# Whole 32-bit probabilities and values in an attention block, two heads in the column halves of the array

## The chip, the cores and the metric

The kernel runs on one NeuronCore of a Trainium2 chip. Its engines work side by side: TensorE (PE, with its weight loads shown apart as PEld), VectorE (DVE), ScalarE (ACT), GpSimd (POOL) and SyncE (SP), which here issues every DMA. The metric is the device time of one execution in microseconds (us), as a median of several runs.

## The reference

The input is `x`, 32 batches of 256 rows of 512 numbers, and one 256x256 adjacency matrix per batch. Everything is float32. Cut to what matters:

```python
h = relu(layernorm(x))
q, k, v = lin(h, q_w), lin(h, k_w), lin(h, v_w)           # 512 -> 512, with biases
edges = ln(attn(q, k, v, mask=adj.T) + h)                  # 8 heads of 64
nodes = ln(h + attn(lin(h), lin(edges), lin(edges), mask=adj))
out = x + ln(nodes + lin(gelu(lin(nodes, w1)), w2))        # 512 -> 2048 -> 512
# attn, of each head: softmax(where(mask > 0, q @ k.T * scale, -inf)) @ v
```

So each batch has two attentions of eight heads. The change is in the last product of an attention, the probabilities times the values.

## The kernel before, in words

**Split products.** Nearly every matrix product is made of operands split into two parts: `hi`, the number rounded to the type float32r, which TensorE multiplies in one pass, and `lo`, the rest, also float32r. A product is then the sum of hi x hi, hi x lo and lo x hi, three matmuls into one PSUM tile (lines L853 to L855 of the projections, L922 of the scores). ACT writes the `hi` part out of PSUM, DVE subtracts it from the PSUM tile and so writes `lo`.

**Order of the work.** Each engine has its own program, written out in full for the attention part, and engines wait for each other by semaphores only. The attention part is a row of 64 halves; a half is one attention of one batch, and after the first two they take turns: the second attention (`att` 2, nodes) of batch k, then the first (`att` 1, edges) of batch k+2. A half has two quads of four heads, a quad two pairs of heads. For each quad TensorE does, in `half`: the scores of two pairs (`scores`, L922, two heads at once in the two row halves of the array), pieces of the next side's projections (`side_pieces`, place 0), the transposes of the quad's probabilities (`transpose_probs`, L940) and of the finished heads of the quad before (`transpose_heads_halves`, L350), more side pieces (place 1), the weighted values of the first pair (`weigh_values`), place 2 of the side pieces, which the first quad of a half has and the second has not, and the weighted values of the second pair. Then the next quad's scores follow. The side pieces are there to keep TensorE busy while the softmax runs elsewhere: DVE takes masked maxima of the scores (`maxima`, L1210), ACT exponentials and their sums (`exps`, L1072), TensorE transposes them into the same PSUM banks `quad_ps`, ACT writes their hi part to SBUF (`probs_hi`, L1080), and DVE the lo part (`probs_lo`, L1216).

**The weighted values.** `v_both` holds for each head 128 columns: the hi part of its 64 value columns and the lo part beside it, the order of the two swapped from one head of a pair to the other. It is the stationary operand, so one matmul makes 128 rows of output: 64 from v hi and 64 from v lo. Each head and each of the two blocks j of 128 keys takes two matmuls (L960 with the probabilities' hi part, L961 with their lo part), so a pair has eight, of 128x256 outputs. The two 64-row groups still have to be added: ACT copies the group of each head that lies on the other partitions (`heads_across`, L316), DVE adds (`heads_sum`, L326) into `heads_t`. Then TensorE transposes these rows in the next quad, and DVE scales them by the inverse sums (`head_rows`, L362).

**After it.** `row_moments` and POOL finish the rows of a half. The rows of att 1 go out to memory, come back turned by blocks (`load_blocks`), and DVE turns each block (`turn_blocks`, L1247) at the end of the second quad of an att 2 half. The feed-forward part that follows (L1591 to L1610) has nothing of the change in it.

Of the kernel before, what the change touches and what calls it, by code (L numbers as in the profile page):

```python
# [12 lines left out]
P = 128  # L13
# [23 lines left out]
QUAD = 4  # L37
# [201 lines left out]
class Rows:  # L239
# [3 lines left out]
    def __init__(self, nc, ctx):  # L243
# [32 lines left out]
        self.heads_part, self.heads_t = sb("heads_part", [P, N]), [sb(f"heads_t{i}", [P, N]) for i in range(2)]  # L276
# [12 lines left out]
        self.s_heads_part = sem("heads_part_ready")  # L289
# [18 lines left out]
    def heads_across(self, act, h, p):  # L308


        pair = h.pos * PAIRS + p
        act.wait_ge(self.s_pv, h.head0 + 2 * p + 2)
        at_least(act, self.s_heads_t, pair)
        for a in range(2):
            own, other = slice(a * HD, (a + 1) * HD), slice((1 - a) * HD, (2 - a) * HD)
            last = act.activation(self.heads_part[own, :], self.heads_ps[p % 2][other, a * N:(a + 1) * N], ACT.Copy)  # L316
        last.then_inc(self.s_heads_part, 1)

    def heads_sum(self, dve, h, p):

        pair = h.pos * PAIRS + p
        dve.wait_ge(self.s_heads_part, pair + 1)
        at_least(dve, self.s_rows_ps, pair - 1)
        for a in range(2):
            own = slice(a * HD, (a + 1) * HD)
            last = dve.tensor_tensor(self.heads_t[p % 2][own, :], self.heads_ps[p % 2][own, a * N:(a + 1) * N],  # L326
                                     self.heads_part[own, :], ALU.add)
        last.then_inc(self.s_heads_t, 1)
# [98 lines left out]
def attention_part(nc, x, adj, adj_t, w, columns, bv1_row, bv2_row, peeled_rows, node_rows, ff_columns, feed, late):  # L427


    with ExitStack() as ctx:  # L430
# [34 lines left out]
        for i in range(2):  # L465
# [6 lines left out]
        v_both = {1: sb("v1", [P, NT, H, P], F32R),  # L472
                  2: place(NT, H * P).rearrange("p t (h n) -> p t h n", h=H)}
# [3 lines left out]
        shared = (nc.sbuf_base + 31) // 32 * 32  # L477
        probs = sb("probs", [P, QUAD, NT, N])
        assert nc.sbuf_base == shared + 4 * QUAD * NT * N
        probs_t_hi = sb("probs_t_hi", [P, QUAD, NT, N], F32R)  # L480

        probs_t_lo = nc.alloc_sbuf_tensor_at("probs_t_lo", [P, QUAD, NT, N], F32R, offset=shared)
# [48 lines left out]
        s_pt_hi = sem("probs_t_hi_ready")  # L531
        s_pt_lo = sem("probs_t_lo_ready")
# [18 lines left out]
        def v_parts(slot, t, lo):  # L551


            quarters = v_both[slot][:, t, :, :].rearrange("p h n -> p (h n)").rearrange("p (c x d) -> p c x d", x=4, d=HD)
            return quarters[:, :, 1:3, :] if lo else quarters[:, :, 0::3, :]
# [292 lines left out]
        def _(pe_eng):  # L848
# [8 lines left out]
            def side_piece(side, j, c):  # L857
# [3 lines left out]
                if j < 2:  # L861
                    if c == 0:
                        at_least(pe_eng, s_hi, side.first + 1 + j + 2 * side.late)
                        at_least(pe_eng, s_lo, side.first + 1 + j + 2 * side.late)
# [13 lines left out]
                if c == 0:  # L878
                    at_least(pe_eng, s_hi, m - 1)
                    at_least(pe_eng, s_lo, m - 1)  # L880
# [28 lines left out]
            def scores(h, p):  # L909

                if p == 0:
                    first = Side(h.att, h.batch, h.par).first
                    pe_eng.wait_ge(s_hi, first + 6)
                    pe_eng.wait_ge(s_lo, first + 6)
                if p % 2 == 0:
                    at_least(pe_eng, s_pt_lo, h.head0 + 2 * p)
# [30 lines left out]
            def weigh_values(h, p):  # L947
                if p == 0:
                    first = Side(h.att, h.batch, h.par).first
                    pe_eng.wait_ge(s_hi, first + GROUPS)  # L950
                    pe_eng.wait_ge(s_lo, first + GROUPS)
                at_least(pe_eng, s_rows, h.pos * PAIRS + p - 1)
                for a in range(2):
                    u = 2 * p + a
                    pe_eng.wait_ge(s_pt_hi, h.head0 + u + 1)
                    pe_eng.wait_ge(s_pt_lo, h.head0 + u + 1)
                    out = heads_ps[p % 2][:, a * N:(a + 1) * N]
                    for j in range(NT):
                        v = v_both[h.slot][:, j, u, :]
                        mm(out, v, probs_t_hi[:, u % QUAD, j, :], start=j == 0, stop=False)  # L960
                        last = mm(out, v, probs_t_lo[:, u % QUAD, j, :], start=False, stop=j == NT - 1)  # L961
                    last.then_inc(s_pv, 1)

            def bias_product(side, n):
# [5 lines left out]
                if n in WEIGHTS_MID:  # L970
                    pe_eng.wait_ge(s_columns, 16 * len(COLUMN_VECTORS))
                    pe_eng.wait_ge(s_lo, side.first + 3)
# [5 lines left out]
                else:  # L978
                    pe_eng.wait_ge(s_b_bcast, 1)
                    pe_eng.wait_ge(s_lo, side.first + 4)  # L980
# [64 lines left out]
        def _(act):  # L1045
            def project_hi(side, j):
# [30 lines left out]
            def probs_hi(h, u):  # L1077
                act.wait_ge(s_probs_t, h.head0 + u + 1)
                at_least(act, s_pv, h.head0 + u - u % QUAD)
                act.activation(probs_t_hi[:, u % QUAD, :, :].rearrange("p t n -> p (t n)"), quad_ps[u % QUAD][:, :],  # L1080
                               ACT.Copy).then_inc(s_pt_hi, 1)
# [56 lines left out]
            def half(h):  # L1138
                for q in range(QUADS):
                    if q == 0 and h.before is not None:  # L1140
                        late.heads_across(act, h.before, PAIRS - 1)
                    elif q:
                        late.heads_across(act, h, 2 * q - 1)
# [6 lines left out]
                    for u in range(q * QUAD, (q + 1) * QUAD):  # L1150
                        probs_hi(h, u)
# [5 lines left out]
                    late.heads_across(act, h, 2 * q)  # L1157
# [19 lines left out]
        def _(dve):  # L1177
            def project_lo(side, j):
                m, bank = side.first + j, proj_ps[j % 2]
                if j < 2:  # L1180
# [5 lines left out]
                    return  # L1186
                dve.wait_ge(s_hi, m + 1)
                if j < 6:
                    kind, pair0 = side.projection(j)
# [658 lines left out]
```

## Time and profile before

| what | value |
|---|---|
| median of 3 runs | 3310.95 us (3308.97 to 3313.49) |
| the profiled execution | 3302.87 us |
| its span, first to last instruction | 3301.1 us |
| granted TensorE clock, mean | 0.992 |
| attention part ends, feed-forward starts | about 1890 us into the span |
| PE busy | 3214.6 us (97%) |
| DVE / ACT / POOL busy | 2266.7 / 1507.4 / 1486.1 us |

The profiled execution is one of its own and lay 8 us below the median. Busy time of PE counts a matmul from its issue to the modelled end of its output, so consecutive matmuls overlap in it; how fast they follow each other is read from the starts in the timeline.

### The profile page before, as it was taken

The numbers are of one execution on the slowest core, as the hardware profiler recorded it, in microseconds if no ns is written. First come the engines' busy times: TensorE is split into PE (matmuls) and PEld (weight loads), VectorE is DVE, ScalarE is ACT, GpSimd is POOL, SyncE is SP. The second block draws the span as 40 slices with busy tenths as digits, with TensorE's granted clock in tenths as the row PEclk, the third lists the DMA queues.
The fourth block names the chain that finished last, engine by engine and source line by source line (L and its number), as shares of the span: only waits on it lengthen the run. The fifth ranks groups of instructions, "written<-read, shape, count | busy, mean of one in ns | idle before, by whom it ended". The sixth has DMA issues, their size and how long they took to land. (4 is left out here: it accounts for less than half of the span.)

```text
span 3301.1 us, 66534 instructions
## 1 busy us (share of the span) xinstructions
PE 3214.6 (97%) x24140; PEld 2821.5 (85%) x24140; DVE 2266.7 (69%) x5751; ACT 1507.4 (46%) x4141; POOL 1486.1 (45%) x1130
## 2 busy tenths in 40 slices
PE   7999999999999999999999799999999999999998
PEld 7898988989999889888999688888888888888886
DVE  6788888888888888888888754444444444444444
ACT  5666666676766666666766621111111111111111
POOL 1455555565555555565555333333333333333334
PEclk9999999999999999999999899999999999999999
DMA  3222223223323223223322241111111111111110
GB/s 123 60 73 75 75 75 81 71 75 80 76 72 77 69 74 81 72 75 79 77 72 69 77 141 51 52 52 51 51 51 51 51 40 35 40 46 41 51 52 26
DMA packets 521809, 217.82 MB, mean 66 GB/s; under 512 B 385472, under 2 KB 465344, under 8 KB 521536
## 3 DMA queue, kind: packets, MB, share of 16 engines
q1 hardware_dynamic: 521536, 214.24, 24.3%
q8 instruction: 164, 2.69, 0.3%
q14 instruction: 109, 0.89, 0.1%
HBM read 148.14 MB, written 66.06 MB: 65 GB/s over the span
## 5 line engine op out<-in xcount | busy, mean ns | idle before, releaser
L853 PE MATMUL proj_ps<-matrices 128*128 128x256 f32 (+1 forms) x2560 | 808.1, 316 | 8.5 <-DVE matrices L1184 4.1
L854 PE MATMUL proj_ps<-matrices 128*128 128x256 f32 (+1 forms) x2560 | 781.0, 305 | 0.0
L855 PE MATMUL proj_ps<-matrices 128*128 128x256 f32 (+1 forms) x2560 | 779.5, 304 | 0.0
L1650 ACT ACTIVATE hid<-hid_ps,b_c 128x512 f32<-128x512 f32 x256 | 176.6, 690 | 1157.7 <-PE hid_ps L1593 1157.7
L1691 DVE CAST hid_hi<-hid 128x512 fp32r<-128x512 f32 x256 | 156.3, 611 | 713.6 <-ACT hid L1650 713.6
L853 PEld LDWEIGHTS proj_ps<-matrices 128*128 128x128 f32 x2560 | 488.4, 191 | 51.2 <-issue 10.0
L1072 ACT ACTIVATE probs<-quad_ps,neg_max 128x256 f32<-128x256 f32 x1024 | 468.6, 484 | 87.2 <-DVE neg_max L1210 78.2
L855 PEld LDWEIGHTS proj_ps<-matrices 128*128 128x128 f32 x2560 | 489.2, 191 | 21.6
L854 PEld LDWEIGHTS proj_ps<-matrices 128*128 128x128 f32 x2560 | 489.4, 191 | 15.7
L1210 DVE CUSTOM_DVE_ANT_0 quad_ps<-quad_ps,mask 128x256 f32<-128x256 f32 x1024 | 402.0, 458 | 12.7 <-PE quad_ps L922 9.0
L1591 PE MATMUL hid_ps<-z_t_hi,matrices 128*128 128x512 f32 x1024 | 399.6, 390 | 3.2 <-PEq L430 2.6
L1593 PE MATMUL hid_ps<-z_t_hi,matrices 128*128 128x512 f32 x1024 | 399.3, 390 | 0.0
L1592 PE MATMUL hid_ps<-z_t_lo,matrices 128*128 128x512 f32 x1024 | 399.3, 390 | 0.0
L1608 PE MATMUL out_ps<-matrices,hid_hi 128*128 128x512 f32 x1024 | 398.4, 389 | 0.0
L1609 PE MATMUL out_ps<-matrices,hid_hi 128*128 128x512 f32 x1024 | 398.4, 389 | 0.0
L1610 PE MATMUL out_ps<-matrices,hid_lo 128*128 128x512 f32 x1024 | 398.4, 389 | 0.0
L1540 POOL TENSOR_TENSOR rstd<-var,neg_half 128x4 f32<-128x4 f32 x15 | 15.3, 1018 | 748.9 <-DVE var L1707 748.9
L1216 DVE TENSOR_TENSOR probs_t_lo<-quad_ps,probs_t_hi 128x512 fp32r<-128x512 f32 x512 | 338.5, 682 | 18.8 <-ACT probs_t_hi L1080 18.5
L316 ACT ACTIVATE heads_part<-heads_ps 64x256 f32<-64x256 f32 x512 | 193.6, 378 | 281.0 <-DVE heads_t L326 188.6
L1080 ACT ACTIVATE probs_t_hi<-quad_ps 128x512 fp32r<-128x512 f32 x512 | 264.6, 604 | 43.1 <-PE quad_ps L940 43.0
L397 POOL TENSOR_SCALAR rows<-rows,row_mv,row_rstd 128x512 f32<-128x512 f32 x128 | 265.5, 2083 | 6.7
L1693 DVE TENSOR_TENSOR hid_lo<-hid,hid_hi 128x512 fp32r<-128x512 f32 x256 | 254.0, 992 | 8.8
(139 smaller groups left out, 6553.8 us busy)
## 6 DMA issues: line engine op xcount, KB each, us to landing
pe<-x SPq DMA_DIRECT2D x32, 512.0 KB, 3.6
pe_rows<-pe SPq DMA_DIRECT2D x32, 512.0 KB, 2.8
pe_again<-pe_rows SPq DMA_DIRECT2D x32, 512.0 KB, 4.0
node_rows<-rows SPq DMA_DIRECT2D x64, 256.0 KB, 2.9
z_blocks<-node_rows SPq DMA_DIRECT2D x64, 256.0 KB, 4.2
z<-node_rows SPq DMA_DIRECT2D x16, 1024.0 KB, 6.8
xr<-x SPq DMA_DIRECT2D x16, 1024.0 KB, 8.5
out<-xr SPq DMA_DIRECT2D x64, 256.0 KB, 2.0
```

The source lines that it names most:

```text
L853: mm(out, stat_hi, mov_hi, start=first, stop=False)
L854: mm(out, stat_hi, mov_lo, start=False, stop=False)
L855: return mm(out, stat_lo, mov_hi, start=False, stop=last)
L1072: last = act.activation(probs[:, u % QUAD, t, :], quad_ps[u % QUAD][:, t * N:(t + 1) * N], ACT.Exp, bias=neg_max[:, u % QUAD, t:t + 1], sc ...
L1210: last = dve.tensor_tensor_reduce(s, s, mask[h.slot][:, t, :], -SCALE, 3e38, ALU.add, ALU.min, neg_max[:, u % QUAD, t:t + 1])
L1216: dve.tensor_tensor(probs_t_lo[:, u % QUAD, :, :].rearrange("p t n -> p (t n)"), quad_ps[u % QUAD][:, :], probs_t_hi[:, u % QUAD, :, :].re ...
L1591: mm(o, feed.w1(0, d, f), z_t_hi[:, d, :], start=d == 0, stop=False)
L1592: mm(o, feed.w1(0, d, f), z_t_lo[:, d, :], start=False, stop=False)
L1593: last = mm(o, feed.w1(1, d, f), z_t_hi[:, d, :], start=False, stop=d == DC - 1)
L1608: mm(o, hid_hi[f % 2][:, s], feed.w2(0, f), start=f == 0, stop=False)
L1609: mm(o, hid_hi[f % 2][:, s], feed.w2(1, f), start=False, stop=False)
L1610: last = mm(o, hid_lo[f % 2][:, s], feed.w2(0, f), start=False, stop=f == FT - 1)
```

## The change

The transposed probabilities are written out of PSUM once, as float32 (`probs_out`, ACT); `probs_lo` and the buffer `probs_t_lo` are gone. The values are written out of PSUM once, as float32, into `v_rows`; their lo part on DVE is gone. `weigh_values` multiplies float32 by float32. The stationary operand of a head is now 64 columns wide, and the two heads of a pair write to partitions 0 to 63 and 64 to 127 of the same columns of `heads_ps`: in the built program their matmuls have a tile of 128 rows by 64 columns at column 0 and column 64, where L960 and L961 had the whole 128x128 array. Both heads' sums are then complete in PSUM, so `heads_across` and `heads_sum` are replaced by one copy on ACT, `heads_out`. `head_rows` stands on DVE where `probs_lo` stood. Waits for lo parts that no longer exist are taken out, and `exps` waits for the transposes of the quad before instead of its weighted values. `low_parts` only counts the lo parts that are left.

```diff
-    def heads_across(self, act, h, p):
+    def heads_out(self, act, h, p):
         act.wait_ge(self.s_pv, h.head0 + 2 * p + 2)
-        at_least(act, self.s_heads_t, pair)
-        for a in range(2):
-            own, other = slice(a * HD, (a + 1) * HD), slice((1 - a) * HD, (2 - a) * HD)
-            last = act.activation(self.heads_part[own, :], self.heads_ps[p % 2][other, a * N:(a + 1) * N], ACT.Copy)
-        last.then_inc(self.s_heads_part, 1)
-    def heads_sum(self, dve, h, p):
...
+        at_least(act, self.s_rows_ps, pair - 1)
+        act.activation(self.heads_t[p % 2][:, :], self.heads_ps[p % 2][:, 0:N], ACT.Copy).then_inc(self.s_heads_t, 1)
...
             def weigh_values(h, p):
-                for a in range(2):
-                    u = 2 * p + a
-                    pe_eng.wait_ge(s_pt_hi, h.head0 + u + 1)
-                    pe_eng.wait_ge(s_pt_lo, h.head0 + u + 1)
-                    out = heads_ps[p % 2][:, a * N:(a + 1) * N]
-                    for j in range(NT):
-                        v = v_both[h.slot][:, j, u, :]
-                        mm(out, v, probs_t_hi[:, u % QUAD, j, :], start=j == 0, stop=False)
-                        last = mm(out, v, probs_t_lo[:, u % QUAD, j, :], start=False, stop=j == NT - 1)
-                    last.then_inc(s_pv, 1)
+                pe_eng.wait_ge(s_probs_out, h.head0 + 2 * p + 2)
+                for j in range(NT):
+                    for a in range(2):
+                        u = 2 * p + a
+                        last = mm(heads_ps[p % 2][a * HD:(a + 1) * HD, 0:N], v_rows[h.slot][:, j, u * HD:(u + 1) * HD],
+                                  probs_t[:, u % QUAD, j, :], start=j == 0, stop=j == NT - 1)
+                last.then_inc(s_pv, 2)
...
-                    act.activation(v_parts(side.slot, t, 0), bank[:, :].rearrange("p (c a d) -> p c a d", c=PAIRS, a=2),
-                                   ACT.Copy).then_inc(s_hi, 1)
+                    act.activation(v_rows[side.slot][:, t, :], bank[:, :], ACT.Copy).then_inc(s_hi, 1)
...
             def exps(h, u):
-                at_least(act, s_pv, h.head0 + u - u % QUAD)
+                at_least(act, s_probs_t, h.head0 + u - u % QUAD)
...
                     side_splits(h, q, 0)
-                    for u in range(q * QUAD, (q + 1) * QUAD):
-                        probs_lo(h, u)
-                        if u % QUAD < 2 and ended is not None:
-                            if u == QUAD and h.att == 2 and not h.is_last:
-                                dve.wait_ge(s_pe_again, (h.batch + 1) * 16)
-                            late.head_rows(dve, ended, (2 * q - 2 + u % QUAD) % PAIRS)
+                    if ended is not None:
+                        if q and h.att == 2 and not h.is_last:
+                            dve.wait_ge(s_pe_again, (h.batch + 1) * 16)
+                        for p in ((2 * q - 2) % PAIRS, (2 * q - 1) % PAIRS):
+                            late.head_rows(dve, ended, p)
                     side_splits(h, q, 1)
```

The built programs show what TensorE finds at the end of the first quad of an att 1 half before: the last projection of place 1, the first pair's weighted values, and the projection of place 2. Names end in buffer numbers; `proj_ps` is a projection's PSUM tile, `matrices` holds weights and their inputs.

```order
L855 MATMUL proj_ps1<-matrices 128x256
L960 MATMUL heads_ps0<-probs_t_hi,v1 128x256
L961 MATMUL heads_ps0<-probs_t_lo_62,v1 128x256
L960 MATMUL heads_ps0<-probs_t_hi,v1 128x256
L961 MATMUL heads_ps0<-probs_t_lo_62,v1 128x256
L960 MATMUL heads_ps0<-probs_t_hi,v1 128x256
L961 MATMUL heads_ps0<-probs_t_lo_62,v1 128x256
L960 MATMUL heads_ps0<-probs_t_hi,v1 128x256
L961 MATMUL heads_ps0<-probs_t_lo_62,v1 128x256
L853 MATMUL proj_ps0<-matrices 128x256
```

And with the change, at the same place of an att 2 half (x4 are four in a row: key block 0 of the two heads, then key block 1 of the two heads):

```order
L831 MATMUL proj_ps0<-matrices 128x256
L832 MATMUL proj_ps0<-matrices 128x256
L833 MATMUL proj_ps0<-matrices 128x256
L935 MATMUL heads_ps0<-probs_t,v2_62 64x256 x4
L831 MATMUL proj_ps0<-matrices 128x256
L832 MATMUL proj_ps0<-matrices 128x256
L833 MATMUL proj_ps0<-matrices 128x256
```

Eight matmuls of the whole array became four that write 64 partitions each, and they still stand between two projections that use the whole array. At the end of the second quad both pairs stand together, ahead of the next scores:

```order
L833 MATMUL proj_ps1<-matrices 128x512
L935 MATMUL heads_ps0<-probs_t,v2_62 64x256 x4
L935 MATMUL heads_ps1<-probs_t,v2_62 64x256 x4
L900 MATMUL quad_ps0<-k1_hi,q1_hi 128x256
L900 MATMUL quad_ps1<-k1_hi,q1_hi 128x256
```

On DVE, from the second quad's side splits of an att 1 half to the next half's maxima (ISA is the maximum instruction), before:

```order
L1194 SCALAR_TENSOR_TENSOR k_lo<-proj_ps,e2n_k_b_col,k_hi 128x256 x2
L1216 TENSOR_TENSOR probs_t_lo<-quad_ps,probs_t_hi 128x512
L362 TENSOR_TENSOR rows_49<-heads_ps,inv_sums 128x256
L1216 TENSOR_TENSOR probs_t_lo<-quad_ps,probs_t_hi 128x512
L362 TENSOR_TENSOR rows_49<-heads_ps,inv_sums 128x256
L1216 TENSOR_TENSOR probs_t_lo<-quad_ps,probs_t_hi 128x512 x2
L1199 TENSOR_TENSOR matrices<-proj_ps,matrices 128x4x128 x2
L326 TENSOR_TENSOR heads_t<-heads_ps,heads_part 64x256 x2
L1210 ISA quad_ps,neg_max<-quad_ps,mask 128x256
```

and with the change:

```order
L1212 STREAM_TRANSPOSE turned<-blocks 128x512
L1212 STREAM_TRANSPOSE blocks<-blocks 128x512
L1169 SCALAR_TENSOR_TENSOR k_lo<-proj_ps,e2n_k_b_col,k_hi 128x256 x2
L346 TENSOR_TENSOR rows_49<-heads_ps,inv_sums 128x256 x2
L1181 ISA quad_ps,neg_max<-quad_ps,mask 128x256
```

Everything between the scaled head rows and the maxima is gone from DVE there.

## Rows read from the trace of the kernel before

**Rows 1.** The page, busy time, share of the span and instructions of each engine.

```profile
PE 3214.6 (97%) x24140; PEld 2821.5 (85%) x24140; DVE 2266.7 (69%) x5751; ACT 1507.4 (46%) x4141; POOL 1486.1 (45%) x1130
```

**Rows 2.** Busy time in two stretches: attention, and feed-forward; then the granted clock.

```profile
300.00:1800.00 1500.00, 1471.71 (x14725) 1351.44 (x14725) 1288.57 (x3890) 1023.80 (x3098) 838.78 (x657) 1.00 0.30 75
1900.00:3280.00 1380.00, 1379.42 (x6086) 1142.09 (x6085) 661.34 (x961) 227.77 (x325) 477.18 (x333) 1.00 0.18 52
```

**Rows 3.** Waits: engine, line, releaser: us in total, times, longest.

```profile
ACT probs L1072 <- DVE neg_max L1210: 78.2, 66, 2.8
...
PE quad_ps L940 <- ACT probs L1072: 48.5, 98, 4.6
```

**Rows 4.** Timeline, end of an att 2 half: PE, then DVE (start, us).

```profile
882.89 0.39 PE L922 MATMUL quad_ps<-k_hi,q_hi 64*128 64x256 f32 x2
...
889.93 0.46 PE L940 MATMUL quad_ps<-ident,probs 64*128 64x64 f32 x8 [0.46 <-ACT probs L1072]
...
882.84 0.86 DVE L326 TENSOR_TENSOR heads_t<-heads_ps,heads_part 64x256 f32<-64x256 f32 x2 [0.43 <-ACT heads_part L316]
883.73 0.71 DVE L1247 STREAM_TRANSPOSE turned<-blocks 128x512 f32<-128x512 f32 x1
884.47 0.71 DVE L1247 STREAM_TRANSPOSE blocks<-blocks 128x512 f32<-128x512 f32 x1
885.21 0.43 DVE L1210 CUSTOM_DVE_ANT_0 quad_ps<-quad_ps,mask 128x256 f32<-128x256 f32 x1
```

**Rows 5.** Timeline of DVE, between the two quads of a half.

```profile
898.58 0.85 DVE L326 TENSOR_TENSOR heads_t<-heads_ps,heads_part 64x256 f32<-64x256 f32 x2
899.46 0.43 DVE L1210 CUSTOM_DVE_ANT_0 quad_ps<-quad_ps,mask 128x256 f32<-128x256 f32 x1
```

**Rows 6.** Groups on DVE and ACT, kept apart by shape: busy us, mean ns.

```profile
L1216 DVE TENSOR_TENSOR probs_t_lo<-quad_ps,probs_t_hi 128x512 fp32r<-128x512 f32 x512 | 338.5, 682 | 18.8 <-ACT probs_t_hi L1080 18.5
...
L326 DVE TENSOR_TENSOR heads_t<-heads_ps,heads_part 64x256 f32<-64x256 f32 x512 | 214.8, 419 | 34.0 <-ACT heads_part L316 30.5
...
L316 ACT ACTIVATE heads_part<-heads_ps 64x256 f32<-64x256 f32 x512 | 193.6, 378 | 281.0 <-DVE heads_t L326 188.6 <-PE heads_ps L961 86.1 <-PEq L430 3.3
...
L1061 ACT ACTIVATE k_hi<-proj_ps,e2n_k_b_col 128x256 fp32r<-128x256 f32 x128 | 54.9, 492 | 27.5 <-PE proj_ps L855 27.5
```

**Rows 7.** Timeline of PE: weighted values, scores, projections, in that order.

```profile
911.28 0.28 PE L960 MATMUL heads_ps<-probs_t_hi,v 128*128 128x256 f32 x1
911.40 0.28 PE L961 MATMUL heads_ps<-probs_t_lo,v 128*128 128x256 f32 x1
911.61 0.39 PE L922 MATMUL quad_ps<-k_hi,q_hi 64*128 64x256 f32 x2
911.84 0.28 PE L922 MATMUL quad_ps<-k_lo,q_hi 64*128 64x256 f32 x2
...
913.02 0.28 PE L922 MATMUL quad_ps<-k_hi,q_lo 64*128 64x256 f32 x2
913.23 0.39 PE L853 MATMUL proj_ps<-matrices 128*128 128x256 f32 x1
913.46 0.28 PE L854 MATMUL proj_ps<-matrices 128*128 128x256 f32 x1
```

**Rows 8.** Groups on PE: products of whole float32 operands, a bias at setup.

```profile
L983 PE MATMUL proj_ps<-pe_again,turned 128*128 128x512 f32 x4 | 3.6, 1055 | 0.0
...
L983 PE MATMUL proj_ps<-blocks,turned 128*128 128x512 f32 x4 | 1.9, 592 | 0.0
```

**Rows 9.** Timeline of the weight loads of those products; then that stretch's windows row.

```profile
94.84 0.19 PEld L983 LDWEIGHTS proj_ps<-blocks,turned 128*128 128x128 f32 x1 [0.38 <-issue]
95.27 0.19 PEld L983 LDWEIGHTS proj_ps<-blocks,turned 128*128 128x128 f32 x1 [0.24 <-issue]
95.70 0.19 PEld L983 LDWEIGHTS proj_ps<-blocks,turned 128*128 128x128 f32 x1 [0.24 <-issue]
...
94.80:96.60 1.80, 1.80 (x6) 0.80 (x5) 1.17 (x2) 0.00 (x0) 0.00 (x0) 1.00 0.00 0
```

More of the change, by code:

```diff
@@ L275, in __init__ @@
                    for i, n in enumerate(("q2_hi", "q2_lo", "k2_hi", "k2_lo"))]
-        self.heads_part, self.heads_t = sb("heads_part", [P, N]), [sb(f"heads_t{i}", [P, N]) for i in range(2)]
+        self.heads_t = [sb(f"heads_t{i}", [P, N]) for i in range(2)]
         self.ident = sb("ident", [P, P])
@@ L471, in attention_part @@
         edge_t_hi, edge_t_lo = place(DC, N), place(DC, N)
-        v_both = {1: sb("v1", [P, NT, H, P], F32R),
-                  2: place(NT, H * P).rearrange("p t (h n) -> p t h n", h=H)}
+        v_rows = {1: sb("v1", [P, NT, D]),
+                  2: nc.alloc_sbuf_tensor_at("v2", [P, NT, D], F32, offset=feed.base + 4 * taken[0])}
         pe = late.pe
@@ L863, in side_piece @@
                         at_least(pe_eng, s_hi, side.first + 1 + j + 2 * side.late)
-                        at_least(pe_eng, s_lo, side.first + 1 + j + 2 * side.late)
+                        at_least(pe_eng, s_lo, low_parts(side.first + 1 + j + 2 * side.late))
                     if c == 0 and j == 0:
@@ L971, in bias_product @@
                     pe_eng.wait_ge(s_columns, 16 * len(COLUMN_VECTORS))
-                    pe_eng.wait_ge(s_lo, side.first + 3)
+                    pe_eng.wait_ge(s_lo, low_parts(side.first + 3))
                     for o in range(DC):
@@ L979, in bias_product @@
                     pe_eng.wait_ge(s_b_bcast, 1)
-                    pe_eng.wait_ge(s_lo, side.first + 4)
+                    pe_eng.wait_ge(s_lo, low_parts(side.first + 4))
                     for c in range(CH):
@@ L1140, in half @@
                     if q == 0 and h.before is not None:
-                        late.heads_across(act, h.before, PAIRS - 1)
+                        late.heads_out(act, h.before, PAIRS - 1)
                     elif q:
-                        late.heads_across(act, h, 2 * q - 1)
+                        late.heads_out(act, h, 2 * q - 1)
                     if q == 0 and h.own_turn:
@@ L1156, in half @@
                         weight_hi(WEIGHTS_IN_QUADS[q])
-                    late.heads_across(act, h, 2 * q)
+                    late.heads_out(act, h, 2 * q)
                     side_splits(h, q, 2)
@@ L1330, in half @@
                     if ended is not None:
-                        late.heads_sum(dve, ended, (2 * q - 1) % PAIRS)
                         inverse_sums(ended, (q - 1) % QUADS)
@@ L1353, in half @@
                     side_splits(h, q, 2)
-                    late.heads_sum(dve, h, 2 * q)
                     if h.is_first:
@@ L1641, in setup @@
             def setup():
-                late.heads_across(act, last_rows, PAIRS - 1)
+                late.heads_out(act, last_rows, PAIRS - 1)
             def do_pass(r, par, i, last=False):
@@ L1677, in setup @@
             def setup():
-                late.heads_sum(dve, last_rows, PAIRS - 1)
+                pass
             def split(r, f):
```

66 lines of the change are left out of this document (21 added, 45 removed).

## The prediction

> **What bounds the kernel now.** The page comes first: TensorE is busy for 97% of the span and no other engine for 70% [rows 1]. The windows view splits that. In the feed-forward stretch TensorE has 1379 of 1380 us and the other engines are mostly idle, and the change touches nothing there; in the attention stretch it is short of the stretch by 28 us in 1500 [rows 2]. So time can come or go in two ways only: TensorE's own work in the attention halves, and the little that it waits there. The waits view says for whom it waits: the transposes of the probabilities wait for the exponentials, 48.5 us in all, 98 times in 128 quads; ahead of that ACT waits for DVE's maxima, 78.2 us [rows 3]. The timeline shows why. Scores start at 882.89, but the maxima at 885.21, 2.3 us later, since DVE does a heads sum and two block turns first, and the transposes then wait 0.46 us at 889.93 [rows 4]. Between the two quads of a half the maxima start right behind a heads sum of 0.85 us [rows 5]. DVE is late there, with two pieces of work that it does for the weighted values.
>
> **The change, part by part.** The sum is made for the 64 halves, against the profiled execution's 3302.87 us, whose span is 3301.1; that one lay 8 us below the median, so the difference is then put on the median of 3310.95.
>
> *What leaves DVE and ACT.* DVE loses 512 lo parts of the probabilities and 512 heads sums, 338.5 and 214.8 us [rows 6], and the lo parts of the values. None of that is on TensorE's path by itself; what counts is the 48.5 us above. Without the sum of 0.85 us the maxima between the quads of a half start when the scores are there. At the end of an att 2 half the block turns stay ahead of the maxima, but the sum ahead of them goes too, and it had itself waited 0.43 us for ACT [rows 4]. What could keep them late is the load of the blocks, which the turns wait for; its chain starts from the head rows, which now come two lo parts earlier. Bounds: 0 if the maxima stay as late, 48.5 if every such wait goes. I take 45, near the upper end, since the work that delays the maxima is removed and not moved. On ACT a copy of 128x256 takes the place of two of 64x256 (378 ns each); by its nearest row, 492 ns [rows 6], that is 0.26 us less a pair. ACT is not what TensorE waits for once the maxima are early, so this counts as nothing; without that cover it could be worth 0.26 us a pair at most, 67 us in all, which the wait of 48.5 already bounds.
>
> *TensorE's matmuls.* Now the eight matmuls of a pair follow each other every 0.12 us (911.28, 911.40) [rows 7]: 0.96 us a pair, 3.84 a half. Whole float32 products are in this trace too, a bias product at setup. The program issues four of them and the groups list eight matmuls, four from each of two weight tiles, so one product is two passes, each with a weight load of its own [rows 8]. At the full granted clock the loads of these passes follow each other every 0.43 us for 512 columns (94.84, 95.27, 95.70) [rows 9]. My estimate for 256 columns is half, 0.215 us: one step. A pair after the change is four products, eight passes.
>
> How many steps eight passes take depends on whether the two heads' halves of the array run at once. No row shows column halves. The nearest rows are the row halves of the scores: `x2` in the timeline is two matmuls that start together, and a pair of them takes the same 0.12 us as one [rows 7]. So halves can overlap; bounds are 4 steps (all overlap) and 8 (none). I take 5, because passes start in program order and the two of one head stand next to each other: head a first, head a second, head b first, head b second, then the same for the second block of keys. A head's second pass needs the half that its first still fills, and the other head's first stands behind it. So step 1 has one pass alone, steps 2 to 4 two each, step 5 the last one alone. Two pairs in a row, as in the second quad, share a step: 9. A half then has 5 + 5 + 9 = 19 steps, 4.085 us, against 3.84: +0.245, times 64: **+16 us**.
>
> The Trainium skill, "TensorE: Matmul & The Clock Gate", section "Measured speedup vs the span model", has packed tiles finish in one matmul's time plus some 4 ns for each further tile; by that a pair is 4 steps and the sum ends at -21 us (the first rival). The same page, "What overlaps and what doesn't", says that matmuls start and end in program order, which is what makes it 5 here. Rows of before agree with both only for row halves whose matmuls alternate.
>
> *Changes of the array's shape.* From the weighted values, which use the whole array, to the scores in row halves, the starts go 911.40, 911.61, 911.84 where 0.12 each would be usual: 0.20 us lost. Back to the whole array, 913.02, 913.23, 913.46: again 0.20 [rows 7]. The weighted values used to have the projections' shape. Now they have another, so the first quad gains three such changes (into the first pair, out to place 2, into the second pair) and the second quad one; the change ahead of the scores was there already. In 61 halves that is 4 each and in the three without place 2 two each: 250. Bounds are 0 (columns alone cost nothing) and 0.20; I take 0.20, the row of the only changes there are: **+50 us**.
>
> *Sum.* +16 + 50 - 45 = **+21 us**; 3324 beside the profiled 3303, and 3332 on the median.
>
> **The rivals.**
>
> *The halves pack perfectly (ends faster).* Four steps a pair: 16 x 0.215 = 3.44 us a half, -0.40, times 64 -26; with +50 and -45 the sum is -21: 3290. For it: row halves overlap at no visible cost. Against it: the two passes of one product stand together. It decides at a pair of 0.94 us, where the sum is zero.
>
> *The halves do not overlap.* Eight steps a pair, 32 a half, 6.88 us: +3.04, times 64 +195; sum +200: 3511. For it: both halves need all 128 rows, and the stream of probabilities is a different one for each, where row halves share the rows between them; no row shows two streams on the same rows.
>
> *Weight loads stay in the open.* After a change of shape the second matmul comes 0.23 us after the first where 0.12 is usual (911.61, 911.84) [rows 7], which I read as a load of 0.11 us that nothing hides. If each change from head a to head b shows such a load, half a step, a pair takes 6.5 steps and two in a row 12.5: 25.5 a half, 5.48 us, +1.64, times 64 +105; sum +110: 3421. Against it: in a bias product the next load starts with the matmul before it [rows 9]. The page named above says that loads overlap matmuls in flight only where the row group differs, and column halves share all row groups; the whole-array rows contradict it, and no row here tests it for column halves.
>
> *The exponentials stay late.* The block turns wait for memory, or the heads copy sits ahead of the exponentials on ACT, and the 48.5 us stay: +16 + 50 = +66: 3377. Against it: the sums that delay the maxima are gone.
>
> **How the numbers follow.** Forecast 0.42, perfect packing 0.20, no overlap 0.16, open loads 0.13, late exponentials 0.06, something not named 0.03. The forecast's own range goes from 0.10 us a change and the whole wait gone (16 + 25 - 48.5 = -8: 3303) to 0.20 and 35 us gained (+31: 3342). The range takes in all but no overlap and what isn't named: 3282 to 3425, which holds 0.81. A measurement of this kernel tells about 0.2% (7 us) from no change. Faster: nearly all of perfect packing and the low end of the forecast, 0.26. Same: 0.12. Slower: 0.62.
>
> **What would show it.** In the changed profile: starts of the weighted values' passes, with pairs 0.215 us apart that start together except at each end (5 steps); if all start in pairs, the first rival; if none does, the second; if pairs start 0.1 us apart, the third. Around them, gaps of about 0.2 us to the projections on either side. In the waits, the transposes' wait for exponentials near zero, and the maxima about 1 us after the scores' start in every quad. I am wrong if passes run at another speed than half of the bias product's, if a change into column halves costs much less or more than 0.20 us, or if DVE stays late for the block turns.

## The result, and the profile after

| what | before | after |
|---|---|---|
| median of four runs | 3310.69 us (3308.97 to 3313.49) | 3258.99 us (3258.11 to 3262.71) |
| ratio, with its 95% interval | 1 | 0.9843 (0.9829 to 0.9858) |
| the profiled execution, its span | 3302.87, 3301.1 us | 3259.02, 3257.2 us |

The kernel became 51.7 us faster. Forecast were 3332 us, within 3282 to 3425: the sign was wrong, and the range did not hold the time.

The page of the kernel after, busy time of each engine; TensorE has nearly as much as before, DVE a quarter less [rows 1]:

```profile
PE 3206.2 (98%) x24140; PEld 2688.6 (83%) x24140; DVE 1681.6 (52%) x4599; ACT 1410.5 (43%) x3885; POOL 1484.4 (46%) x1130
```

The windows view of the kernel after, in the same two parts as [rows 2] (the second begins earlier, since the attention part ends earlier): stretch, then busy time of PE, PEld, DVE, ACT, POOL, and the granted clock.

```profile
300.00:1800.00 1500.00, 1498.42 (x15035) 1270.38 (x15030) 823.03 (x2990) 968.01 (x2950) 850.37 (x667) 1.00 0.31 77
1860.00:3240.00 1380.00, 1379.26 (x6086) 1141.70 (x6085) 659.10 (x957) 227.00 (x324) 477.24 (x333) 1.00 0.19 50
```

In the attention stretch TensorE is now short of the stretch by 1.6 us, where it was short by 28 [rows 2]; the feed-forward part is as it was. So the stalls are gone, and what the change costs on TensorE is inside its busy time. The waits view of the kernel after says who waits now:

```profile
ACT probs L1046 <- DVE neg_max L1181: 197.1, 128, 3.2
DVE quad_ps L1181 <- PE quad_ps L900: 187.1, 106, 6.4
...
DVE turned L1212 <- DMA blocks<-edge_rows: 140.6, 30, 6.1
...
PE quad_ps L918 <- ACT probs L1046: 12.9, 11, 3.6
```

The transposes' wait fell from 48.5 us, 98 times, to 12.9 us, 11 times. DVE, which was late for the scores, now waits for them: 187.1 us. ACT waits longer for the maxima than before (197.1 against 78.2 us [rows 3]), and that costs nothing: it comes to them earlier. The timeline at the end of an att 2 half, the place of [rows 4], PE first:

```profile
864.76 1.03 PE L935 MATMUL heads_ps<-probs_t,v 128*64 128x256 f32 x8
865.72 0.39 PE L900 MATMUL quad_ps<-k_hi,q_hi 64*128 64x256 f32 x2
...
871.84 0.71 PE L918 MATMUL quad_ps<-ident,probs 64*128 64x64 f32 x16
```

```profile
864.93 0.71 DVE L1212 STREAM_TRANSPOSE turned<-blocks 128x512 f32<-128x512 f32 x1 [4.44 <-DMA blocks<-edge_rows]
865.67 0.71 DVE L1212 STREAM_TRANSPOSE blocks<-blocks 128x512 f32<-128x512 f32 x1
866.85 0.43 DVE L1181 CUSTOM_DVE_ANT_0 quad_ps<-quad_ps,mask 128x256 f32<-128x256 f32 x1 [0.47 <-PE quad_ps L900]
```

The maxima start 1.1 us after the scores (865.72 to 866.85), where it was 2.3 us, and all sixteen transposes run in one piece. The two block turns still stand ahead of the maxima; they now wait for memory, 4.44 us here, and end just early enough. That is the next thing to become late, as an experiment below shows.

The weighted values, and what stands around them, in PE's timeline of the kernel after:

```profile
903.90 0.28 PE L832 MATMUL proj_ps<-matrices 128*128 128x256 f32 x1
904.02 0.28 PE L833 MATMUL proj_ps<-matrices 128*128 128x256 f32 x1
904.23 1.08 PE L935 MATMUL heads_ps<-probs_t,v 128*64 128x256 f32 x8
905.24 0.39 PE L831 MATMUL proj_ps<-matrices 128*128 128x256 f32 x1
905.46 0.28 PE L832 MATMUL proj_ps<-matrices 128*128 128x256 f32 x1
```

The trace has two matmuls, the two passes, for each of a pair's four products, and the row of a pair puts the eight together. The windows view of that line alone counts the passes that are under way in a stretch (x), and the record of each start, in ns, gives the steps:

```profile
904.20:904.40 0.20, 0.17 (x2) 1.00 0.00 0
904.40:904.60 0.20, 0.20 (x4) 1.00 0.00 0
```

```
904226 904232   904492 904499   904708 904715   904924 904931
```

Two passes start 6 or 7 ns apart, four times: 266 ns for the first step, then 216 and 216. The step is the predicted 0.215 us, and there are four of them and not five. With the 0.21 us from the projection to the first pass (0.12 is usual) the way into the columns costs 0.09 + 0.05 = 0.14 us. The way out costs 0.20: 309 ns from the last start to the next projection, and another 0.22 to the second, where 0.216 and 0.12 are usual.

**Where the time went, by halves.** From one half's first score to the next's, halves of before alternated between 28.03 and 28.73 us (medians; the odd ones averaged 29.01). With the late starts of the transposes taken out a half was 27.66. After, nearly every half is 27.91. So TensorE's own work is up by 0.25 us a half, some +16 us in 64. The late starts are gone, but for 0.02 us: over the 56 halves in the middle, 28.52 us each on average, they were 0.86 us a half.

### The profile page after: what moved, and what is told of

It is laid out like the page before. It is cut to its first block and busy times, and to the rows that moved or that the text cites. A ratio compares the mean times of both kernels' runs of the same rounds, so it can differ in the third digit from the quotient of the medians.

```text
span 3257.2 us, 64550 instructions
## 1 busy us (share of the span) xinstructions
PE 3206.2 (98%) x24140; PEld 2688.6 (83%) x24140; DVE 1681.6 (52%) x4599; ACT 1410.5 (43%) x3885; POOL 1484.4 (46%) x1130
## 5 line engine op out<-in xcount | busy, mean ns | idle before, releaser
L1046 ACT ACTIVATE probs<-quad_ps,neg_max 128x256 f32<-128x256 f32 x1024 | 468.7, 483 | 197.1 <-DVE neg_max L1181 197.1
L1181 DVE CUSTOM_DVE_ANT_0 quad_ps<-quad_ps,mask 128x256 f32<-128x256 f32 x1024 | 397.5, 460 | 200.2 <-PE quad_ps L900 187.1
L1054 ACT ACTIVATE probs_t<-quad_ps 128x512 f32<-128x512 f32 x512 | 264.5, 604 | 95.1 <-PE quad_ps L918 95.0
L935 PE MATMUL heads_ps<-probs_t,v 128*64 128x256 f32 x2048 | 263.6, 389 | 1.5 <-DVE rows L346 1.5
L1553 PEld LDWEIGHTS hid_ps<-z_t_hi,matrices 128*128 128x128 f32 x1024 | 192.7, 188 | 47.0 <-issue 6.9
```

What stands on the lines that cost most here:

```text
L1046: last = act.activation(probs[:, u % QUAD, t, :], quad_ps[u % QUAD][:, t * N:(t + 1) * N], ACT.Exp, bias=neg_max[:, u % QUAD, t:t + 1], sc ...
L1181: last = dve.tensor_tensor_reduce(s, s, mask[h.slot][:, t, :], -SCALE, 3e38, ALU.add, ALU.min, neg_max[:, u % QUAD, t:t + 1])
L1553: mm(o, feed.w1(0, d, f), z_t_hi[:, d, :], start=d == 0, stop=False)
```

## The experiments

**1. The order of the two heads' products.** All four passes of head a come ahead of those of head b:

```diff
-                for j in range(NT):
-                    for a in range(2):
+                for a in range(2):
+                    for j in range(NT):
```

> The four products of a pair are issued head by head (a with both key blocks, then b) where the change alternates the heads. Theory A, each column half takes its next pass whenever it is free, whatever stands between in the program: eight passes still take 4 steps of 0.216 us, and the time stays at 3259 us within 7. Theory B, passes start in program order and pair up only because the two heads' products alternate: a's last and b's first overlap at best, 7 steps, +0.65 us for each of 256 pairs, +166 us, 3425.

Measured: 3262.32 us (3260.91 to 3263.58), ratio to before 0.986 (0.9842 to 0.9879); a steady half is 27.96 us. Starts of a pair, in ns:

```
906232 906245   906498 906512   906714 906728   906930 906944
```

Again four steps of two. The starts within a step are 13 or 14 ns apart and not 6 or 7; the price is 0.05 us a half. So the order in which the program lists the passes does not decide how many steps they take. The records do not say which head a pass belongs to; that each step holds one pass of either head is the reading that fits, and not something that a row shows.

**2. The same products on the whole array.** A pair's values are one stationary operand of 128 columns, each head's product makes 128 rows of which 64 are used, and nothing runs side by side. ACT copies each head's 64 rows, two copies a pair:

```diff
...
-                        last = mm(heads_ps[p % 2][a * HD:(a + 1) * HD, 0:N], v_rows[h.slot][:, j, u * HD:(u + 1) * HD],
-                                  probs_t[:, u % QUAD, j, :], start=j == 0, stop=j == NT - 1)
+                        out, v = heads_ps[p % 2][:, a * N:(a + 1) * N], v_rows[h.slot][:, j, 2 * p * HD:2 * (p + 1) * HD]
+                        last = mm(out, v, probs_t[:, u % QUAD, j, :], start=j == 0, stop=j == NT - 1)
```

> The same whole float32 products, but each head multiplies the 128 value columns of both heads on the whole array, and ACT copies each head's own 64 rows (two copies of 64x256). No column halves, so no pairing and no added change of shape. Theory A (halves pack, 0.864 us a pair, and the four changes of shape of a half cost 0.63 us): eight steps of 0.215 us, 1.72 us a pair, +219 us, less 39 us of shape changes: about 3439. If changes of shape cost nothing: 3478. If the gain were DVE's alone and the products hidden: 3259 or less.

Measured: 3432.65 us (3430.00 to 3433.44), ratio 1.0378 (1.0358 to 1.0397), and a steady half of 30.71. Eight steps a pair, 32 a half, are 6.91 us at 0.216, against 3.84 before: 27.66 + 3.07 = 30.73. So the step has the size that was taken, and the column halves do halve the steps.

**3. TensorE's old products in the new kernel.** Eight float32r matmuls a pair on the whole array, as before the change, each head's probabilities taken twice as there is no lo part. ACT makes two copies of 64x256 a pair; all else is the new kernel's:

```diff
...
+                        mm(out, v, probs_t[:, u % QUAD, j, :], start=j == 0, stop=False)
+                        last = mm(out, v, probs_t[:, u % QUAD, j, :], start=False, stop=j == NT - 1)
```

> TensorE has the work of before (eight float32r matmuls of the whole array a pair, both with the same probabilities, so that the low parts are left out and the result is not the reference's), DVE and ACT have the work of the change. Theory A, the gain is DVE's and TensorE's own part of the change costs 0.24 us a half: 15 us below the change, 3244. Rival, the gain needs TensorE's packing (25 us): 3284.

Measured: 3243.91 us (3242.46 to 3244.44), ratio 0.9807 (0.9788 to 0.9825), a steady half of 27.62. This splits the result: 3258.99 - 3243.91 = +15 us is what the new products cost TensorE, and the rest, 63 us against the kernel before in the same runs (3306.72), comes from the work that left DVE and from what waited for it. ACT is as busy in this kernel as before the change (1508.2 against 1507.4 us), so the 63 us are not owed to copies that ACT no longer makes.

**4. One way into and out of the columns less.** A piece of the projections moves from place 2 to place 1, so that both pairs of the first quad stand together; its split moves with it, and so ahead of the row moments on DVE:

```diff
-    ([(2, 0), (2, 1), (3, 0)], [(3, 1), (4, 0)], [(4, 1)]),
+    ([(2, 0), (2, 1), (3, 0)], [(3, 1), (4, 0), (4, 1)], []),
...
-SIDE_SPLITS = [([2], [3], [4]), ([5], [6, 7], [])]
+SIDE_SPLITS = [([2], [3, 4], []), ([5], [6, 7], [])]
```

> The change, with the projection piece of place 2 moved ahead of the first pair, so that the two pairs of the first quad stand together as in the second: two changes of the array's shape less in 61 halves (0.14 us into column halves and 0.20 us out). Theory A: 61 x 0.34 = 21 us less, 3238. Rival, changes of shape are only moved idle time: 3259 within 7. Rival, the split of that group now sits ahead of DVE's row moments and the waits for exponentials come back: over 3259.

Measured: 3343.07 us (3333.53 to 3346.87), ratio 1.011 (1.009 to 1.013). The halves tell two things. Even ones are 27.57 us, 0.34 less: the price of one way in and out, 0.14 + 0.20. Odd ones became 30.48. The waits of this kernel, then DVE's timeline at one such place:

```profile
DVE turned L1212 <- DMA blocks<-edge_rows: 236.2, 30, 9.3
...
PE quad_ps L918 <- ACT probs L1046: 78.2, 63, 3.6
```

```profile
902.49 0.71 DVE L1212 STREAM_TRANSPOSE turned<-blocks 128x512 f32<-128x512 f32 x1 [7.19 <-DMA blocks<-edge_rows]
903.24 0.71 DVE L1212 STREAM_TRANSPOSE blocks<-blocks 128x512 f32<-128x512 f32 x1
903.88 0.40 DVE L1181 CUSTOM_DVE_ANT_0 quad_ps<-quad_ps,mask 128x256 f32<-128x256 f32 x1
...
913.66 0.88 DVE L1169 SCALAR_TENSOR_TENSOR q_lo<-proj_ps,e2n_q_b_col,q_hi 128x256 fp32r<-128x256 f32 x2 [2.86 <-ACT q_hi L1036]
915.18 0.87 DVE L1169 SCALAR_TENSOR_TENSOR k_lo<-proj_ps,e2n_k_b_col,k_hi 128x256 fp32r<-128x256 f32 x2 [0.65 <-ACT k_hi L1036]
915.98 1.27 DVE L364 BATCH_NORM_STATS2 row_stats<-rows 128x6 f32<-128x512 f32 x2
```

The moments (L364) stand behind the second split, which waits for ACT. Behind them come the normalised rows, their way to memory and back, and the block turns, which now wait up to 9.3 us; the maxima stand behind the turns, and TensorE waits.

Part of the loss is TensorE's clock, as the windows view shows. In this profile 11 of the 28 odd halves in the middle have a stretch at the lower clock, granted 0.50 (1.2 GHz), behind TensorE's waits; in one of them TensorE had waited 0.93 us at 1196.86 and 1.36 us at 1198.69:

```profile
1199.40:1202.80 3.40, 3.40 (x30) 3.28 (x25) 1.63 (x4) 3.23 (x6) 1.67 (x2) 0.50 0.25 82
```

These 11 halves average 31.84 us, the other 17 odd ones 30.00; my estimate from that is some 20 of the 75 us by which this profile's span is longer than that of the kernel after. In the kernel after no half in the middle has such a stretch.

**5. The same, with the moments between the two splits.** DVE does the split of group 3, the row moments, then the split of group 4:

```diff
-                    for j in h.splits[q][place]:
+                    rest = h.splits[0][1][1:] if q == 0 else []
+                    for j in (h.splits[q][1][:1] if q == 0 and place == 1 else rest if q == 0 and place == 2 else
+                              h.splits[q][place]):
```

> The changed kernel with the pairs of head group 4 moved to stand behind the pairs of group 3 in the first quad, so that 32 column products follow one another and one way into and out of the columns is saved in each half; the moments of the ended rows stand on VectorE behind the split of group 3 and ahead of the split of group 4, so that no split of group 4 delays them.
> Theory A (each way into and out of the columns costs 0.14 + 0.20 us, and the block chain of the last run was late only because the moments stood behind a split): 61 x 0.34 = 21 us below the changed kernel, 3238 us, about 6 below the kernel with the old products; steady halves of 27.57 us, both kinds.
> Rival (the block chain is late for another reason, the split of group 4 ahead of the maxima itself): VectorE reaches the first maxima 1.3 us (one split) later than in the changed kernel, the transposes of the exponentials wait again, 3259 us or more.
> Rival 2 (the moments still land late because two splits instead of one stand ahead of the row statistics): halves of the first product stay above 28.5 us, 3290 us or more.

Measured: 3242.89 us (3240.39 to 3243.30), ratio 0.9798 (0.9785 to 0.9811). It is 16 us below the kernel after, where 21 were expected, and no slower than run 3, which leaves out the lo parts. PE's timeline has the two pairs in one row:

```profile
870.57 1.95 PE L935 MATMUL heads_ps<-probs_t,v 128*64 128x256 f32 x16
```

```profile
DVE turned L1212 <- DMA blocks<-edge_rows: 149.3, 30, 6.0
...
PE quad_ps L918 <- ACT probs L1046: 12.3, 8, 3.6
```

Most halves are 27.59 us, 0.32 less than in the kernel after. The odd ones average 27.71, a few of them up to 28.45, which is the missing part; what holds up those few was not followed. Both rivals fall: the block turns wait hardly longer than after the change (140.6 us).

**6. The kernel before once more.** It is run unchanged, to see how far its profiles differ.

> The kernel before, profiled once more. The profiled execution of before lay 8 us under its median. Theory A, its waits for exponentials differ from run to run by when the turned blocks land: the profile shows the same busy times and TensorE's wait before the transposes between 45 and 65 us, moving with the time. Rival: the wait stays at 48.5 and the 8 us lie in the feed-forward part or around the span.

Measured: 3308.73 us (3304.99 to 3311.71). This profile's span is 3308.0 us, 7 more than the one that the prediction stood on, and all of it lies in the attention part: its last half starts at 1869.2 us, where it was 1862.3. The transposes' wait, 53.2 us against 48.5, shows 4.7 of the 7:

```profile
PE quad_ps L940 <- ACT probs L1072: 53.2, 97, 4.6
```

**7. DVE's work given back as idle work.** DVE adds or subtracts a row that nobody reads, where it did the heads sums and the lo parts of the probabilities; TensorE's work is that of the kernel after.

```diff
+                        spare_sums()
...
+                    for u in range(q * QUAD, (q + 1) * QUAD):
+                        spare_lo(h, u)
...
+                    dve.wait_ge(late.s_heads_t, h.pos * PAIRS + 2 * q + 1)
+                    spare_sums()
```

> The change, with DVE given idle work of the same shapes, counts and places as the heads sums and the low parts of the probabilities that it lost (on unrelated numbers; the low parts of the values are left out). TensorE and ACT as in the change. Theory A, the gain is DVE's lateness: the waits for exponentials come back, about 45 to 60 us, 3304 to 3319, which is 15 us above before or a little under. Rival, DVE's load is beside the point and the gain is TensorE's: 3259.

Measured: 3372.82 us (3369.40 to 3373.88), ratio 1.0193 (1.0176 to 1.021). That is more than was taken away, and it isn't a test of it: an idle operation of 128x512 took 1038 ns where the lo part took 682, one of 64x256 took 596 where a sum took 419 [rows 6].

**8. Only the sums.** The idle sums alone:

> The same with only the idle work in place of the heads sums (0.85 us twice a quad), not that of the low parts. Theory A1, the sums just ahead of the maxima make them late: most of the waits come back, 30 to 50 us above the change, 3290 to 3309. Theory A2, it is the whole chain of DVE's quad, which the low parts fill: within 10 us of the change, 3259 to 3269.

Measured: 3287.85 us (3286.49 to 3289.82), ratio 0.9937 (0.9921 to 0.9954): 29 of the 67 us are lost again (51.7 gained and 15 paid make 67). Halves are 28.02 and 28.74 us. That looks like the kernel before, but TensorE's own work in them is 0.25 us longer: they lose 0.47 us a half, where the kernel before lost 0.86. The idle sums took 496 ns, a fifth too long.

**9. Idle work of fewer columns.** 320 columns in place of 512 and 176 in place of 256, against run 7:

```diff
-                spare_op(slice(0, P), D, ALU.subtract)
+                spare_op(slice(0, P), 320, ALU.subtract)
...
```

> The changed kernel with VectorE given idle operations in the places of those that the change took away, of the size that makes one of them as long as the one it stands for (320 columns instead of 512, 176 instead of 256, by the durations of the earlier run: 1038 ns for 512 and 596 ns for 256). TensorE's work is that of the changed kernel.
> Theory A (TensorE's own sum of the change is about +14 us, steps -25 and shape changes +39, and the rest is VectorE's work that no longer delays the maxima): the waits come back whole, so the time is that of the kernel before plus 14 or somewhat above, 3305 to 3325 us.
> Rival (the gain is not VectorE's work that went but the low parts that ScalarE and the tiles no longer carry): 3288 us or less, near the run that has only the idle sums.

Measured: 3298.55 us (3297.66 to 3302.45), ratio 0.9971 (0.996 to 0.9982), between the two expectations. DVE's busy time is 2281 us, as before the change [rows 1], and 40 us come back, not all 67. The total is right but its parts are not: the idle operations in the place of the lo parts took 832 ns, where 682 were wanted, those in the place of the sums 468 for 419, and the 128 lo parts of the values are missing.

```profile
L1190 DVE TENSOR_TENSOR spare<-bv_row 128x320 f32<-128x320 f32 x512 | 416.0, 832 | 19.7 <-ACT probs_t L1055 19.6
```

In this kernel ACT is free of the sums, though; before, it could not copy a pair's heads until DVE had added those of the pair before (188.6 us of waits [rows 6]).

**10. ACT's part too.** Two copies a pair, each pair waiting for the idle sums of the pair before:

```diff
+        at_least(act, self.s_spare_sums, 2 * pair)
+        for a in range(2):
+            own = slice(a * HD, (a + 1) * HD)
+            last = act.activation(self.heads_t[p % 2][own, :], self.heads_ps[p % 2][own, 0:N], ACT.Copy)
```

> The kernel with the idle operations of the right size on VectorE, and on ScalarE too what the kernel before did there: the copy of a pair's heads is made in two copies of 64x256 instead of one of 128x256, and it waits until VectorE has done the idle sums of the pair before, as the copies before waited for the true sums; the idle sums wait for the copies.
> Theory A (the waits that the idle load alone did not bring back, some 18 us, were this to and fro between ScalarE and VectorE): the time of the kernel before plus TensorE's +14, about 3320 us, and steady halves of 28.7 us on average.
> Rival (the to and fro costs nothing, and what is missing lies in the low parts of the values or in the place of the maxima): 3303 us or less, as with the idle operations on VectorE alone, 3298.5.

Measured: 3309.55 us (3308.04 to 3311.21), ratio 1.0 (0.9991 to 1.001): 11 us more, between the expectations again. The waits now look like those of before:

```profile
ACT heads_t L315 <- DVE spare_sum L1208: 200.8, 123, 4.9
...
PE quad_ps L924 <- ACT probs L1052: 45.8, 98, 5.9
```

**11. The lo parts of the values as well.**

```diff
                 if j > 5:
+                    spare_op(slice(0, P), 320, ALU.subtract)
                     return
```

> The kernel of the last run (idle operations on VectorE, two copies a pair and the to and fro on ScalarE) with an idle operation also in the place of each low part of the values, 128 of them, and with the idle operations that stand for low parts held to 651 ns by the larger tile that they had two runs ago (they took 834 ns in the smaller one, against 682 ns for the low parts of the probabilities).
> Theory A (the low parts of the values are the rest of VectorE's work that delays the maxima, and TensorE's own sum is +14): some 10 us above the last run, about 3320 us.
> Rival (the low parts of the values cost nothing, since they stand where VectorE has time): the same as the last run or somewhat less for the shorter operations, 3300 to 3310 us.

Measured: 3320.55 us (3316.10 to 3325.80), ratio 1.0033 (1.0022 to 1.0045), 62 us above the kernel after: nearly all of the 67 is back. With TensorE's +15 and no gain the kernel would have been at 3324. One reservation: the idle operations are not the work that they stand for. Those in the place of the lo parts took 832, 834 and 831 ns in runs 9, 10 and 11. The 651 ns that the expectation above gives to run 9 are the mean of that run's two sizes, 128x320 and 64x176, so the larger tile had made nothing shorter, and here it did not either. DVE carried some 90 us more than before the change (2353 against 2267 us busy), and GpSimd was busy for longer too (1552, 1553 and 1559 us in runs 9 to 11, 1486 before). How the 62 us divide among the sums, the lo parts and the to and fro with ACT, and how much of them is owed to operations that are too long, is therefore not known. That DVE's work, and ACT's waits for it, bring the stalls back is shown; the size of the whole, 63 us, is run 3's, which has no idle operations.

## Why the prediction was wrong, step by step

Between the forecast, +21 us, and the result, -51.7, lie 73 us: 41 of them in the steps of a pair, 11 in the changes of shape, and about 20 in the waits.

**"I take 5, because passes start in program order": this step failed.** It made +16 us out of what is -25: 16 steps of 0.216 us a half in place of 19, 3.46 us against 3.84. Run 1 shows that a program that lists one head's passes first still takes four steps, and run 2 that without column halves there are eight. That each half of the array takes its next pass as it comes free is the reading of these two. The rows that the step stood on, the row halves of the scores [rows 7], had starts that were together, and that reading alone would have given four; a rule about order was put above it. By the Trainium skill, "TensorE: Matmul & The Clock Gate", section "Measured speedup vs the span model", a further tile costs some 4 ns; in this trace the two starts of a step lie 6 or 7 ns apart.

**Changes of shape, +50: right in kind, mis-sized.** The way out of the columns is the row's 0.20 us, but the way in is 0.14. A half gains three ways in and one out, 0.62 us, so +39 for 61 such halves and three smaller ones. Runs 4 and 5 measure a pair of such ways by taking it out: 0.34 and 0.32 us a half.

Together: -25 + 39 = +14, where the prediction had +66; run 3 measured +15.

**The waits, -45 within a bound of 48.5: the bound was wrong.** 63 to 67 us came back (the two differ by the kernel before's own medians in two sets of runs, 3306.72 and 3310.69). The 48.5 us of [rows 3] are idle time after the modelled end of the matmul before, and the next could have started ahead of that end. At 889.93 [rows 4] the row shows 0.46 us; the eight transposes ahead of it in that trace are these:

```profile
889.01 0.46 PE L940 MATMUL quad_ps<-ident,probs 64*128 64x64 f32 x8
```

After the change sixteen of them and the next piece are 0.55 us apart (871.84 to 872.39), so eight take 0.27; the second eight could have started at 889.28 and lost 0.65, 0.19 more than the row says. The 56 halves in the middle test this on the whole trace. Their own waits row, in the kernel before, is

```profile
PE quad_ps L940 <- ACT probs L1072: 30.5, 84, 1.4
```

and 30.5 + 84 x 0.19 = 46.5; the halves themselves lost 56 x 0.86 = 48 us, or 50 when they are measured against run 3's, which have the same matmuls in 27.62 us. For all 98 waits, 48.5 + 98 x 0.19 makes 67 us, and after the change 12.9 + 11 x 0.19 = 15 are left: 52 gained, where the prediction had 45. The two profiles show 59 (43.9 us between their spans, and 15 paid); the other 7 are for the most part outside the 56 halves in the middle. There TensorE also stood at its lower clock (granted 0.50, 1.2 GHz) for about 9 us longer before the change than after it (49.1 against 40.0 us in all), which I estimate at under 5 us; the rest was not followed. The medians show 67, since the profile of before lay 8 us below its median, and run 6 shows that its stalls vary from run to run.

**DVE's lateness as the cause: right.** The maxima start 1.02 or 1.13 us after the scores in all but three of the 112 quads in the middle, as was forecast; run 3 has the whole gain with TensorE's old work, and runs 7 to 11 bring stalls back by giving DVE work in the same places. The exponentials' looser wait, for the transposes in place of the weighted values, is not behind the gain: in the waits view of the kernel before, their one row is the wait for the maxima [rows 3]. That copies on ACT count as nothing was too simple: of the gain up to 11 us hang on ACT's second copy and its wait for DVE's sums (run 10), in a row that the prediction quoted [rows 6] and took for no term of its own.

**The rivals.** Perfect packing is what happened; its 3290 us were too high, by the changes of shape and the waits. Passes that do not overlap were seen only in run 2, where there are no column halves. Open weight loads did not show: no step is longer than 0.27 us. Late exponentials happened in run 4, in the way that the prediction named, the load of the blocks.

## What to carry to other kernels

A wait row counts from the modelled end of the instruction before; what a wait costs is read from starts, or from the length of a whole round against one without a stall, and here it was half as much again (48 against 30.5 us). Products in column halves ran two passes at a time here in both orders that were tried, and each change between whole, row and column tiles cost 0.14 to 0.20 us: once the products were cheap, taking one such change a half out was worth 16 us, and it first cost 84, because a chain through memory hung on one operation that the move had pushed back. Before an instruction is moved, ask which chain begins behind it. And work that is put in to stand for other work has to be measured by itself, by shape: a mean over two shapes hid here that it was too long.

## What was not expected of the hardware

- Changing into 128x64 columns costs less (0.14 us) than changing out of them or into and out of row halves (0.20).
- VectorE's idle operations, which read both operands from SBUF, took about twice as long when they started during a GpSimd instruction. In run 7, 241 of the 512 operations of 128x512 started while GpSimd did nothing and took 682 ns (674 to 693); the other 271 took 1444 ns in the median, up to 1774. Both kinds, and GpSimd's instructions, in its timeline:

```profile
911.40 0.68 DVE L1190 TENSOR_TENSOR spare<-bv_row 128x512 f32<-128x512 f32 x1
911.49 3.45 POOL L772 TENSOR_TENSOR pe_again<-pe_again,bv_row 128x512 f32<-128x512 f32 x2
912.34 1.45 DVE L1190 TENSOR_TENSOR spare<-bv_row 128x512 f32<-128x512 f32 x1
```

- The lo part of the probabilities, which has one operand in PSUM, took 681 ns in the median in both cases (213 and 299 of them, kernel before). The feed-forward part of that kernel has subtractions of 128x512 with both operands in SBUF (`hid_lo`): 693 ns beside no GpSimd instruction (176 of them), 1659 beside one (80). So idle work that stands for other work has to read from the same memories, and not only have the same shape.
